# Multiplying unread constants on TensorE through every layer norm of a twelve-stage decoder

**Profile.** One profiled execution on the slowest core, in us unless ns is written; L12 is line 12 of the kernel. 1 busy time (PEld: TensorE's weight loads), 2 busy tenths in 40 slices (PEclk: granted clock), 3 DMA queues, 4 the chain that ended last, 5 costly groups with the idle time before them and its releaser, 6 DMA issues.

```text
span 2535.2 us, 35356 instructions
## 1 busy us (share of the span) xinstructions
PE 2321.0 (92%) x13163; PEld 1944.3 (77%) x13173; DVE 1569.6 (62%) x2598; ACT 1156.2 (46%) x2070; POOL 1089.6 (43%) x857
## 2 busy tenths in 40 slices
PE   7999998998997999999799697699779999988996
PEld 6899976886885779997688576578558999867883
DVE  5677735565226777773677766724654777447777
ACT  3477632443332346665244354234334666533433
POOL 2455513442444755552255407757211555224430
PEclk9999999999999999999899799899889999999999
DMA  7422221221333221215133153222033122332320
GB/s 255 162 100 92 90 70 37 64 62 38 99 91 146 92 71 67 83 35 199 47 118 108 64 175 100 67 68 87 26 145 125 67 67 67 130 105 88 104 86 17
DMA packets 85901, 235.62 MB, mean 93 GB/s; under 512 B 8836, under 2 KB 26244, under 8 KB 77425
## 3 DMA queue, kind: packets, MB, share of 16 engines
q1 hardware_dynamic: 75520, 186.82, 22.2%
q0 software_dynamic: 10224, 46.69, 5.5%
HBM read 211.43 MB, written 22.05 MB: 92 GB/s over the span
## 4 chain that ended last, share of the span: by engine, by line
PE 58%; DVE 25%; issue 9%; ACT 7%; DMA 2%; POOL 1%; ACTq 0%; SPq 0%; DVEq 0%; POOLq 0%
PE banks L778 12%; DVE arena L2340 8%; PE bank L778 8%; PE banks L1412 5%; DVE arena_r L2447 5%; PE bank L987 5%; PE bank L1145 5%; ACT arena_r L1608 3%; PE bank L1437 2%; PE banks L1116 2%; PE bank L1371 2%; PE banks L1131 2%; PE banks L1130 2%; ACT arena L1626 2%; PE banks L1100 2%
## 5 line engine op out<-in xcount | busy, mean ns | idle before, releaser
L2954 POOL TENSOR_TENSOR arena<-arena 128x1024 f32<-128x1024 f32 x192 | 364.1, 1896 | 427.4 <-DVE arena L2344 427.4
L778 PE MATMUL bank<-arena_r 128*128 128x256 f32 (+1 forms) x2731 | 444.4, 307 | 4.3 <-POOL arena_r L3018 2.5
L778 PEld LDWEIGHTS bank<-arena_r 128*128 128x128 f32 x2731 | 366.3, 190 | 24.7 <-issue 4.9
L1608 ACT ACTIVATE arena_r<-bank 128x512 fp32r<-128x512 f32 x446 | 262.8, 594 | 220.4 <-PE bank L945 169.6
L2447 DVE TENSOR_TENSOR arena_r<-bank,arena_r 128x512 fp32r<-128x512 f32 x384 | 263.6, 687 | 38.5 <-ACT arena_r L1608 37.8
L1608 ACT ACTIVATE arena<-banks 128x512 f32<-128x512 f32 (+4 forms) x277 | 158.4, 575 | 274.3 <-PE banks L778 78.3
L778 PE MATMUL banks<-arena_r,kv_r 128*128 128x512 f32 x768 | 256.1, 414 | 1.3 <-DVE arena L2400 1.3
L1626 ACT ACTIVATE arena<-banks,arena 128x1024 f32<-128x1024 f32 x192 | 214.4, 1117 | 77.0 <-DVE arena L2340 74.5
L778 PE MATMUL banks<-arena_r 128*128 128x512 f32 (+1 forms) x917 | 236.2, 396 | 13.7 <-DVE xnT_r L2328 5.7
L2340 DVE TENSOR_REDUCE arena<-banks 128x1 f32<-128x1024 f32 x192 | 234.6, 1222 | 2.6 <-PE banks L778 1.0
L945 PE MATMUL bank<-const,arena 128*128 128x128 f32 x1536 | 229.6, 272 | 5.2 <-DVE kvT_r L2335 2.5
(11 more groups left out here) (322 smaller groups left out, 4405.0 us busy)
## 6 DMA issues: line engine op xcount, KB each, us to landing
arena_r<-kvx SPq DMA_DIRECT2D x32, 1024.0 KB, 5.1
kvx<-arena_r SPq DMA_DIRECT2D x8, 2048.0 KB, 6.6
wo<-in_o_a SPq DMA_DIRECT2D x64, 256.0 KB, 2.7
wq_pair<-in_o_x SPq DMA_DIRECT2D x48, 320.0 KB, 3.7
wq<-in_q_a SPq DMA_DIRECT2D x48, 256.0 KB, 2.7
wq_pair<-in_q_x SPq DMA_DIRECT2D x16, 704.0 KB, 4.1
wq_pair<-in_q_x SPq DMA_DIRECT2D x8, 1216.0 KB, 5.5
arena<-in_q_x SPq DMA_DIRECT2D x8, 1216.0 KB, 5.5
```

The costliest lines, as they stand in the source:

```text
L778: m = pe.matmul(out, w, a, start=start and n == 0, stop=stop and n == len(parts) - 1)
L1608: act.activation(out, in_, ACT.Copy).then_inc(sem(name), 1)
L2954: pool.tensor_tensor(probs[n % 4], probs[n % 4], xinv[n % 4].broadcast_to([P, LK]), ALU.mult).then_inc(sem("normed_x"), 1)
```

**Timings so far.**

- time, median of 3: 2542.78 us (2542.32 to 2548.71)
- profiled execution: its own time: 2536.99 us
- its span: 2535.2 us
- mean granted TensorE clock: 0.965
- busy: PE, DVE, ACT, POOL: 92%, 62%, 46%, 43%
- chain that ended last, by engine: PE 58%, DVE 25%, issue 9%, ACT 7%, DMA 2%
- PE waiting at L763 (transposes of normalised tiles) for L2288 (normalising): 55.0 us, 7 times, longest 14.0

**Reference program.**

```python
x = x + _L0_xattn_ref(_layernorm(x, axis=-1), ctx_512, ...)
x = x + _L0_attn_ref(_layernorm(x, axis=-1), ...)
x = x + _L0_ffn_ref(_layernorm(x, axis=-1), ...)
...
x = x + _L3_ffn_ref(_layernorm(x, axis=-1), L3_ffn_w1, L3_ffn_w2)
return x
```

**Patch.** TensorE gets bursts of matmuls of two constants (an identity and a mask, bfloat16, 256 columns), written to bank 0 (bank 2 for x2) and read by nobody. At nine norms (all but those of x0, x1 and x3) it issues 20, waits until all four residual sums are done, issues 8, waits for all four statistics, and issues 24; in f2 and f3 it then waits for two normalised tiles and issues 18 more. In x1 the first two bursts replace the wait at the head of the stage, and the 24 come after `rank_weights(0)`. In a1 there are also 20 before the second rotary product and 26 after the transposes of the latent.

```diff
+            def unread(b, n):
+                for _ in range(n):
+                    pe.matmul(bank[b][:, 0:256], identb[:, :], maskb[:, :, :], start=True, stop=True)
+
+            def busy_adding(st):
+                b = 2 if st == "x2" else 0
+                unread(b, 20)
+                pe.wait_ge(sem("x_added"), TT * STAGES.index(st))
+                unread(b, 8)
+
+            def busy_norm(st):
+                pe.wait_ge(sem("stats_done"), TT * (before(st, "ln") + 1))
+                unread(2 if st == "x2" else 0, 24)
+                if st in ("f2", "f3"):
+                    pe.wait_ge(sem("xn_done"), TT * before(st, "ln") + 2)
+                    unread(0, 18)
+
             def norm_transposes(st):
                 n = before(st, "ln")
+                if st not in XL:
+                    busy_adding(st)
+                if st not in ("x0", "x3"):
+                    busy_norm(st)
                 for t in range(TT):
                     pe.wait_ge(sem("xn_done"), TT * n + t + 1)
...
-                if xi:
+                if st == "x1":
+                    busy_adding(st)
+                elif xi:
                     pe.wait_ge(sem("x_added"), TT * STAGES.index(st))
                 rotated(st) if st == "x1" else folded(st)
...
                 else:
+                    if st == "a1":
+                        unread(0, 20)
                     rope(1, 4)
                     if st == "a1":
                         turn_latent()
+                        unread(0, 26)
                     query(0)
...
+                busy_adding("f2")
+                busy_norm("f2")
                 turn_tokens(0)
                 turn_tokens(1)
                 pe.wait_ge(sem("prep2_done"), 2 * HT1)
...
+                busy_adding("f3")
+                busy_norm("f3")
                 turn_tokens(0)
                 turn_tokens(1)
                 pe.wait_ge(sem("raw_done"), raw_before(st))
```

**Predicted.** Bound: a serial chain around each layer norm, VectorE then TensorE's transposes, with TensorE restarting at half clock. Terms: 2.0 + 2.8 + 1.5 + 7 + 2 + 1.5 + 2 - 2 - 1, about 16 us, taken as 13: 2,530 us, range 2,520 to 2,541.

**After the run.** The kernel needs nearly the same time, 0.3% less.

The kernel with the change takes 2534.73 us (median of 7 runs, 2532.57 to 2537.46) against 2541.93 us (7 runs, 2536.68 to 2548.71): a ratio of 0.997, 95% interval 0.9957 to 0.9984: 7.2 us, a small gain, with an interval that leaves out 1. The mean granted clock rises from 0.965 to 0.982. The profiled execution of the kernel before was one of its quicker ones (2536.99 us), so the two traces differ by 2.7 us of span only.

The account below looks back on a forecast made before the run.

Parts of the forecast that it names:

- The bursts fit into the idle time: At the norms: 52 matmuls of 256 columns, 0.12 us each, take about 6.2 us, inside TensorE's 7.29 us of idling.
- the term of 1 us for each norm: Transposes at full speed gain about 1 us in each of seven norms; VectorE's split of the tiles hides the rest.
- its way to end slower: If bursts do not hold the clock, they end 2 us late at ten norms, about 2,562 us; slower had chance 0.06.
- its 1 us: In x2, which has work of its own before the norm, the 1 us gained is lost again.
- 1.5 at the projection: In a1, the projection that ran at half clock gains about 1.5 us at full clock.
- 2.8 at the query: In a1, 18 products that took 6.93 us, against 4.14 for the same later, gain 2.8 us.
- a2's first 48 products: In a2, they took 13.15 us, the same 48 right after 11.12; full clock was to gain 2.0 us.
- 3 us reckoned for f0: At f0: an estimated 2 us for the stage, besides about 1 us from the transposes at its norm.
- 2.5 for f1: At f1: an estimated 1.5 us for the stage, besides about 1 us from the transposes at its norm.
- 1 each for f2 and f3: In f2 and f3, where VectorE is nearly full anyway, an estimated gain of 1 us each.
- the loss was foreseen: In x1, TensorE waits for weights, so the burst of 24 comes after the tiles are ready and costs about 2 us.

**Why the prediction was right, and where its sum was off.**

The forecast was a gain of about 13 us, from TensorE running at full clock behind the norms, with a time of 2,530 us. The kernel gained 7.2 us (2541.93 to 2534.73, ratio 0.997), a little over half. The time lies inside the stated range of 2,520 to 2,541 us, but that range reached up to within 2 us of the kernel before, so being inside it says little; the mechanism is what held. The main cause is the clock that the bursts, matmuls of constants that nobody reads, hold: with the same bursts at 8 columns in place of 256, all waits kept, the kernel took 2543.32 us against 2544.63 for the kernel before on that chip, and its mean granted clock was 0.964, that of before (0.965), not the change's 0.982. Three other kernels with bursts of 256 columns took 2532.67 to 2536.64 us on that chip.

**The bursts fit into the idle time: right at five of the seven norms.** At a1's norm TensorE idled 7.29 us ahead of the transposes. With the change it waits 0.24 us there, the first transposes come as early after the statistics as before, and they take 2.02 us in place of 3.68. Twenty matmuls of 256 columns took 2.36 us, the 0.12 us each that was reckoned. At a0, f0, a2 and a3 it went the same way, and the first matmul behind the transposes came 1.0 to 1.4 us earlier in all five, as the term of 1 us for each norm had it.

At f1 and x2 it did not, because a1's idle time was taken for that of every norm. TensorE idled 14.00 us at f1's: behind the first 20 matmuls it still waited 10.11 us for the residual sums, the clock fell to half, the other 32 took 6.30 us, and the transposes began 5.08 us after VectorE started to gather the statistics, in place of 3.18. First the kernel before, then with the change:

```profile
1446.29 3.67 PE L763 MATMUL banks<-const,xn 128*128 128x128 f32 x16 [14.00 <-DVE xn L2288]
```

```profile
1440.39 6.30 PE L758 MATMUL banks<-maskb,identb 128*128 128x256 bf16 x32 [10.11 <-DVE x L2339]
1446.52 1.91 PE L787 MATMUL banks<-const,xn 128*128 128x128 f32 x16
```

The forecast had named this as its way to end slower (at half rate the last 24 come 2 us late), but at every norm; among these seven it came at one. The transposes ran at full speed behind it, but the matmul behind them came 0.6 us later than before. In x2, where TensorE has work into the norm, all 52 ran in one row and ended 1.1 us after the tiles were ready; x2 lost its 1 us there, as reckoned. In the seven norms together the first matmuls behind the transposes came 5.3 us earlier, where the sum had 6 with x2's taken off.

**a1: right in its terms.** Reckoned were 1 us at the transposes, 1.5 at the projection and 2.8 at the query. From the start of the gathering of the statistics the first product comes after 7.04 us in place of 8.27 (1.2 us), the projection (the first 48 products) is 1.43 us shorter (5.98 for 7.41), the 18 products at the query 2.5 (4.24 for 6.77 to the next group). At that next group TensorE is 5.1 us ahead. What the sum left out is the next wait: 1.40 us for GpSimd's share of the rotary product, where there was no wait before, and 3.6 us are left behind it and at the end of the stage.

**a2, a0 and a3: the mechanism was right, the size off, because the clock still fell, only later.** The sum treated a norm as done once its idle time was filled; it had no term for a later fall. a2's first 48 products were to gain 2.0 us and took 12.96 us in place of 13.15: the clock fell to half within them, behind a wait of 1.83 us for the split tiles (the transposed tiles' high and low parts). a0 gained 1.2 us up to its first product and lost it to a fall right behind the same wait. With that wait in a0 filled by 12 more matmuls the first products ran at full speed, but the clock fell behind the next wait, 2.13 us for GpSimd, and the 1.51 us gained by then were gone. In other runs that wait brought a fall without any filling, so why it fell there stays open. At a3's end the last 12 products ran at half speed, 5.49 us in place of 3.29, behind waits of 1.07, 0.69 and 0.69 us that stand in both traces. First the kernel before, then with the change:

```profile
2471.67 0.66 PE L1107 MATMUL banks<-const,arena 128*128 128x128 f32 x4 [1.07 <-DVE arena L2626]
2473.01 1.16 PE L1116 MATMUL banks<-arena 128*128 128x128 f32 x8 [0.69 <-ACT arena L1608]
2474.85 3.29 PE L1145 MATMUL bank<-arena_r 128*128 128x512 f32 x12 [0.69 <-ACT arena_r L1608]
```

```profile
2468.96 1.33 PE L1142 MATMUL banks<-arena 128*128 128x128 f32 x8 [0.69 <-ACT arena L1641]
2470.98 5.49 PE L1171 MATMUL bank<-arena_r 128*128 128x512 f32 x12 [0.69 <-ACT arena_r L1641]
```

**f0, f1, f2 and f3: 3 us reckoned for f0, which gave 2.1; 2.5 for f1 and 1 each for f2 and f3, which gave nothing.** In all kernels measured, with and without bursts, f1 took 86.9 to 88.0 us and f2 52.9 to 54.1; f3 took 54.20 us before and 54.24 with the change. f1's burst ran at half clock, as told above. In f2 TensorE finishes its first tiles earlier and then waits for what feeds it, 2.56 us for ScalarE's quantised tile where it had waited 0.59, and the products behind that wait began at half clock. First before, then with the change:

```profile
1832.82 0.78 PE L1498 MATMUL banks<-identb,arena 128*128 128x128 bf16 x11 [0.59 <-ACT arena L2161]
1833.64 1.67 PE L1484 MATMUL banks<-arena 128*128 128x512 bf16 x7
```

```profile
1828.01 1.28 PE L1527 MATMUL banks<-identb,arena 128*128 128x128 bf16 x11 [2.56 <-ACT arena L2194]
1829.51 2.67 PE L1513 MATMUL banks<-arena 128*128 128x512 bf16 x7 [0.22 <-issue]
```

**x1: the loss was foreseen and undersized.** Reckoned were 2 us, for 24 matmuls behind a product that waits for weights. The clock was at half there, so they took 4.64 us and not the 2.9 of 24 times 0.12, ready tiles waited, and the stage was 3.9 us longer. With that one burst taken out the transposes behind the product took 3.62 us in place of 1.91, but began 4.6 us earlier; the stage took 445.59 us in place of 448.89, and the kernel 2532.67 us, ratio 0.9948 (0.9935 to 0.9962).

**The sum.** From the mean clocks and spans, time at half clock went from 177 us (2535.2 x 0.035 x 2) to 91 (2532.5 x 0.018 x 2). The Trainium skill, page "TensorE: Matmul & The Clock Gate", section "Terms", puts the penalty of low clock at its time times the share withheld; as an estimate by that, 86 us less would be worth 43 us. The measurement does not agree: 7.2 us. Counted over the two traces, TensorE was busy with needed work in 105 of the 175 us at half clock before and in 64 of the 89 with the change; in the rest it idled, where a slow clock costs nothing, or ran bursts. As an estimate from these, the 41 us less would give 20 us at full speed. Part of that went into waits for other engines, as at a1's rotary product; where the rest went was not followed up.

**Stage by stage from single traces.** The size also rests on one trace of before, taken for all. a0 took 220.39 us there, and 223.24 and 223.25 in the runs with bursts of 8 columns and with bursts at four other stages alone; with full bursts it took 220.48 to 220.62 in three. A burst at a0 is thus worth nothing against the first and 2.7 us against the others. So the bursts at f0, a1, x2 and a2 alone, which by the stages of the two traces should have come out 6 us below the change, took 2536.64 us, ratio 0.9965 (0.995 to 0.998): no better. How much each norm contributes on average stays open to within some 3 us.

**What to carry to other kernels.**

Filling an engine's idle time to hold its clock paid here only where products on the path that sets the end followed at once, and sometimes only until the next wait: follow the path past the filled gap to the wait behind it, and to the engine that then ends last. Read the idle time of each place by itself; at one norm in seven the gap was so long that the clock fell inside the burst's own wait and the burst came late. Such a burst must sit ahead of a wait that surely ends later than it does, at half clock too; behind a wait for weights it delayed work that was ready, by 3.3 us. A gain made of many small terms needs more than one trace of the kernel before, since a stage whose code was the same differed by 2.9 us between executions (220.39 and 223.25 us).

**What the runs showed of the hardware.**

The clock's falls are not a fixed property of a gap. The same 7.29 us of idling at a0's norm let it fall after 404 us in one execution and before 404 in another, where it was still low at 413; waits of 1.07, 0.69 and 0.69 us at a3's end left it at full speed in one and brought 5.49 us in place of 3.29 in another; a wait of 2.13 us in a0 did nothing with the change, and the clock fell to half behind it in three other kernels, one with the gap ahead of it filled and two with no working burst in that stage. No run here shows what decides it. The spread of the times may have to do with it, which is not shown: in 7 runs each the kernel before ranged over 12.0 us (2536.68 to 2548.71), the kernel with the change over 4.9 (2532.57 to 2537.46).
